# Local attention: ScalarE's copy of the values placed before or behind four exponentials

## The diff under test

In ScalarE's step, the copy of the values of an odd block is issued before the four exponentials and no longer behind them. Copy and exponentials, their waits and their signals stay as they are, and so do the orders of the other engines. An even block has no such copy.

```diff
                         if project and blk % 2 == 0:
                             squares(g, t)
+                        if project and blk % 2:
+                            keep_values(g, par, t)
                         ex = staged(*now, blk, 7)
                         if ex:
                             weights(ex[0], ex[2])
-                        if project and blk % 2:
-                            keep_values(g, par, t)
                         wt = staged(*now, blk, 9)
                         if wt:
                             turned_weights(wt[0], wt[2])
```

## The program it belongs to

```python
x = x + _L0_attn_ref(_layernorm(x), ...)   # linear attention, a scan
x = x + _L0_ffn_ref(_layernorm(x), ...)    # 8 experts, top 2
x = x + _L1_attn_ref(_layernorm(x), ...)   # retention
x = x + _L1_ffn_ref(_layernorm(x), ...)    # 2 local-attention layers
...
def _layer(x, ...):
    q, k, v = jnp.split(shift_token(x) @ wqkv, 3, axis=-1)
    q, k = rotary_xpos(l2norm(q) * qs, l2norm(k) * ksc)
    o = local_attention(q, k, v)            # softmax(q k + mask) v by windows
    x = x + o @ wo
    ...                                     # layer norm, gated feed-forward
```

## The kernel as it stood

| What | Value |
|---|---|
| Time, median of 3 runs | 1552.15 us |
| Profiled execution: own time, span | 1555.41 us, 1553.5 us |
| PE busy | 1245.3 us, 80% |
| DVE busy | 1116.3 us, 72% |
| ACT busy | 874.5 us, 56% |
| POOL busy | 819.6 us, 53% |
| Exponentials (L1861), ACT | 198.6 us, 512 times, 390 ns each |
| Idle on ACT before them | 60.8 us |
| Turns (L1739), PE | 82.5 us, 512 times, 287 ns each |
| Idle on PE before them | 82.5 us, of which 81.4 ended by the copy into VA |

### Its profile

How to read it: one execution, slowest core, us unless ns; L and a number is a source line. 1 busy time by engine, 2 the same in 40 slices (tenths; PEclk the granted TensorE clock), 3 DMA queues, 4 the chain that set the end, 5 groups by cost and what they waited for, 6 DMA issues and landing times. The chain is left out here.

```text
span 1553.5 us, 26326 instructions
## 1 busy us (share of the span) xinstructions
PE 1245.3 (80%) x7828; PEld 820.7 (53%) x7828; DVE 1116.3 (72%) x2560; ACT 874.5 (56%) x2259; POOL 819.6 (53%) x760
## 2 busy tenths in 40 slices
PE   6889999865719994896788888867968888888796
PEld 3333333354508883343566666654646666666464
DVE  1299999848809984566788787844668878788464
ACT  5623333234406561574777777756547777777564
POOL 0063353245754665313566665667556656666663
PEclk9899999957959997797899999998979999999999
DMA  3700000031121223001000000000000000000001
GB/s 113 249 1 0 1 0 1 0 110 39 49 88 36 69 72 129 29 1 50 1 2 2 1 0 1 0 2 0 1 21 1 2 3 1 1 1 0 2 0 55
DMA packets 35030, 44.06 MB, mean 28 GB/s; under 512 B 5620, under 2 KB 24977, under 8 KB 34912
## 3 DMA queue, kind: packets, MB, share of 16 engines
q1 hardware_dynamic: 30304, 34.27, 6.9%
q0 software_dynamic: 4608, 8.47, 1.7%
HBM read 22.65 MB, written 21.12 MB: 28 GB/s over the span
## 5 line engine op out<-in xcount | busy, mean ns | idle before, releaser
L1648 POOL TENSOR_TENSOR W<-W,rden 128x512 f32<-128x512 f32 x128 | 133.1, 1040 | 210.1 <-DVE rden L1954 210.1
L1861 ACT ACTIVATE W<-W,nm 128x128 f32<-128x128 f32 x512 | 198.6, 390 | 60.8 <-DVE nm L1947 60.8
L1924 DVE TENSOR_TENSOR R<-bank,tab 128x1024 f32<-128x1024 f32 x128 | 151.9, 1221 | 56.4 <-ACT sq L1829 55.8
L1633 POOL TENSOR_TENSOR R<-R 128x512 f32<-128x512 f32 x128 | 161.4, 1282 | 38.5 <-DVE R L1924 38.2
L1947 DVE CUSTOM_DVE_ANT_0 W<-bank,mask_q,rn 128x128 f32<-128x128 f32 x512 | 149.7, 348 | 38.9 <-PE bank L1755 33.0
L1739 PE MATMUL bank<-ident,R 128*128 128x128 f32 x512 | 82.5, 287 | 82.5 <-ACT VA L1853 81.4
L1829 ACT ACTIVATE sq<-bank 128x512 f32<-128x512 f32 x128 | 76.2, 597 | 92.1 <-PE bank L1711 87.8
L1194 POOL DMA_INDIRECT expert_rows<-Yt,xin x80 | 82.6, 1032 | 67.6 <-DVE Yt L1167 49.6
L1739 PEld LDWEIGHTS bank<-ident,R 128*128 128x128 f32 x512 | 58.3, 144 | 99.4 <-ACT VA L1853 82.9
L616 DVE TENSOR_TENSOR_SCAN S<-beta,U 128x512 f32<-128x512 f32 x64 | 100.1, 1584 | 0.0
L1861 ACT ACTIVATION_READ_ACCUMULATOR W<-W,nm 128x1 f32 x512 | 96.4, 188 | 0.0
(11 more groups left out here) (308 smaller groups left out, 3512.3 us busy)
## 6 DMA issues: line engine op xcount, KB each, us to landing
expert_slots<-empty SPq DMA_DIRECT2D x8, 650.0 KB, 6.4
xin<-expert_slots SPq DMA_DIRECT2D x8, 650.0 KB, 4.0
expert_rows<-empty SPq DMA_DIRECT2D x8, 512.0 KB, 6.7
pair_rows<-expert_rows SPq DMA_DIRECT2D x16, 256.0 KB, 4.2
expert_raw<-w1e_dram SPq DMA_DIRECT2D x9, 256.0 KB, 2.8
expert_raw<-w2e_dram SPq DMA_DIRECT2D x9, 256.0 KB, 2.9
tok<-x_dram SPq DMA_DIRECT2D x8, 256.0 KB, 4.6
out_dram<-tok_out SPq DMA_DIRECT2D x8, 256.0 KB, 3.6
```

The source lines that it names most:

```text
L1633: nc.gpsimd.tensor_tensor(halves[:, :, 0, :, z, :], halves[:, :, 0, :, z, :], halves[:, :, 1, :, 1 - z, :], ALU.add).then_inc(summed, 1)
L1648: nc.gpsimd.tensor_tensor(x, x, scale.to_broadcast([P, 4, P]), ALU.mult).then_inc(scaled, 1)
L1861: m = nc.scalar.activation(x, x, ACT.Exp, scale=-1.0, bias=nm[:, p % RING, j:j + 1], accum_out=den[:, p % RING, j:j + 1])
L1924: nc.vector.tensor_tensor(R[:, i, qk, :, :].rearrange("p c (h d) -> p c h d", d=DH), x, y.to_broadcast([P, 2, HEADS, DH]), ALU.mult).then_ ...
```

## Expected

The prediction took TensorE's 81.4 us in 58 waits as the most that can be won. It summed 29 x 0.9 = 26 us at best, less some 10 us, to 16 us: 1536 us, range 1520 to 1549.

## On the chip

Change in run time: -3.7%.

The changed kernel takes 1496.37 us (median of 9 runs, 1493.16 to 1499.25) against 1556.21 us before in the same comparison: ratio 0.9627, 95% interval 0.9603 to 0.9652. It is 58 us faster (0.0373 x 1556.21); the forecast was 1536 us with a range of 1520 to 1549.

The account below looks back on a forecast made before the run.

Parts of the forecast that it names:

- The place: Odd blocks of the two local-attention layers: TensorE's second turn waits for ScalarE's copy behind four exponentials, 81.4 us in 58 waits.
- The forecast of 16 us: Whole kernel: 26 us at best from 29 blocks, less some 10 us, so 16 us won and 1536 us expected.
- the clock had no term: TensorE's waits in the odd blocks: priced by their length alone, 1.4 us each, with nothing for the granted clock.
- the copy into PT of their own block: Block without output product: weighted values follow this copy, which ends at 904.3, and start about 904.4 instead of 905.51, 1.1 us.
- the gain of a block: Odd block without output product: 1.1 us earlier weighted values less some 0.2 us for VectorE, leaving 0.9 us.
- new waits and layer ends: Across the attention layers: these were expected to take some 10 us from the 26 us gain.
- the most that could be won: TensorE's second turn in odd blocks: its 81.4 us in 58 waits were taken as the limit of the gain.
- VectorE give back 0.2 us: Block without output product: VectorE, busy nearly throughout after the weighted values start, takes some 0.2 us off the 1.1 us.
- Half the blocks win next to nothing: 29 blocks behind an output product: exponentials 1.2 us later, PT 0.6 us later, weighted values wait for PT, about nothing won.

## Review

### Why the prediction was right in direction and too small

**The place was right.** A layer works in blocks; in the odd ones, which hold a tile's values, the forecast said that TensorE's second turn of rows waits for ScalarE's copy of the values, which stood behind four exponentials (81.4 us in 58 waits), and that the move ends this. It did: no turn waits for the copy any more, and the kernel went from 1556.21 to 1496.37 us. That this wait is the main cause is shown by the run that kept the new order but held the turn back until the exponentials were done: 1560.42 us against 1553.78 us for the kernel before, the whole gain lost. What the end of the wait is worth falls in two shares of the 58.9 us by which the two attention layers shorten: 23.4 us are the clock's, as a kernel with the order of before and the wait filled shows, and 35.5 us the rest, the order's. The forecast of 16 us had nothing for the first and less than half of the second. Three of its steps failed: the clock had no term; the weighted values were thought to wait for the copy into PT of their own block, which made the gain of a block 0.9 and not 1.3 us; and 10 us were taken off for new waits and layer ends, where the first tiles of the layers and the loop's turns won 14.9 us. ScalarE's queue is taken in order; the Trainium skill, "PSUM — Partial Sum Buffer", section "Engine vs sequencer instructions", calls it strictly first in, first out. The trace agrees: before, the copy ran at 903.70 although its values were done at 901.46.

**The clock was missing from the sum: 24 us.** The forecast counted waiting time at one speed, called the 81.4 us of waits the most that could be won, and had no term for the clock. In the kernel before, TensorE's granted clock fell from 2.4 to 1.2 GHz soon after many of these waits and slowed the next tile's products. Before, timeline of TensorE:

```profile
919.84 0.60 PE L1739 MATMUL bank<-ident,R 128*128 128x128 f32 x4
922.35 0.66 PE L1739 MATMUL bank<-ident,R 128*128 128x128 f32 x4 [1.90 <-ACT VA L1853]
...
924.90 0.63 PE L1711 MATMUL bank<-wqkv_hi,hs_lo 128*128 128x512 f32 x1
...
930.95 0.39 PE L1720 MATMUL bank<-wqkv_hi,hs_lo 128*128 128x512 f32 x1
```

Before, windows over the same stretch (the granted clock is the third number from the end of a line, 0.50 is 1.2 GHz):

```profile
921.00:922.00 1.00, 0.00 (x0) 0.00 (x0) 1.00 (x2) 1.00 (x6) 1.00 (x2) 1.00 0.00 0
...
924.00:925.00 1.00, 1.00 (x10) 0.79 (x7) 1.00 (x9) 0.18 (x1) 1.00 (x2) 0.50 0.00 0
925.00:926.00 1.00, 1.00 (x4) 0.81 (x3) 0.32 (x1) 0.00 (x1) 0.94 (x1) 0.50 0.00 0
926.00:927.00 1.00, 1.00 (x3) 0.65 (x3) 0.29 (x1) 0.59 (x1) 0.84 (x2) 0.50 0.00 0
...
928.00:929.00 1.00, 1.00 (x6) 0.87 (x6) 1.00 (x1) 1.00 (x7) 0.00 (x0) 1.00 0.00 0
```

A wait of 1.90 us, then products of 0.63 us at half the clock where the same shape takes 0.39 us at the full one. Tiles with an output product took 9.26 us at full clock and 9.9 to 10.8 us in 12 of 22 cases. After the change, three tiles in a row:

```profile
884.70:894.06 9.36, 8.72 (x89) 6.74 (x89) 8.75 (x34) 7.20 (x26) 7.51 (x9) 1.00 0.00 1
894.06:901.51 7.45, 6.81 (x81) 5.30 (x81) 6.48 (x19) 7.21 (x26) 4.75 (x5) 1.00 0.00 0
901.51:911.24 9.73, 8.73 (x90) 6.75 (x90) 8.58 (x28) 7.25 (x26) 7.08 (x8) 1.00 0.00 1
```

The size was measured by itself: with the order of before, and ten idle products put into the long wait, the copy came no sooner, the clock stayed at 1.00 in all but two of 46 steady tiles, those behind the first eight of a layer (before, 12 of 22 tiles with output product alone were met by a fall), and the kernel took 1529.62 us against 1553.78 us. The Trainium skill, "TensorE: Matmul & The Clock Gate", section "A second HAM failure mode: psum-queue depth-cycling", tells of a kernel in which short idle times between groups of products let the clock swing between its two levels; the rows here show such swings.

**The gain of a tile without output product was 1.3 us, not 0.9.** The forecast let the weighted values wait for the copy into PT of the same block, and VectorE give back 0.2 us. The step that failed is the first: they use the PT of the block before, and after the change they began at 900.20 while the block's own copy into PT began at 900.40. TensorE lost its 2.0 us wait and got one of 0.64 us, for the copy of the turned rows into QK ahead of the next projection; the tile fell from 8.74 to 7.45 us (26.2 us in 20 such tiles, from the kernel with the filled wait to the changed one, so at the same clock). A loss to VectorE wasn't seen: after the change it idled 0.94 us ahead of the tile's rotation, until the squares were there.

**Half the blocks win next to nothing: right at full clock, by another path.** Behind an output product the values come after the exponentials could start, and the forecast let the weighted values wait there for the copy into PT. They don't: they began at 909.93, before that copy (910.13). The turn's wait for the copy into VA, 0.69 us before, gave way to one of 0.64 us for the copy into QK, and in one such tile after the change TensorE also waited 0.36 us ahead of the output product. Before, the wait that ended:

```profile
913.59 0.66 PE L1739 MATMUL bank<-ident,R 128*128 128x128 f32 x4 [0.69 <-ACT VA L1853]
```

At full clock such a tile took 9.26 us before and 9.36 or 9.71 us after, 5.6 us more in 22 of them. So a pair of tiles, one of each kind, won some 1.0 us where the forecast had 0.9: near by luck, since the gain of the one was too small and the loss of the other was put at nothing. Against 1553.78 us before, moving the copy in the blocks without output product alone gave 1503.56 us, most of the gain. Moving it behind output products alone gave 1537.22 us, 17 us less, which is more than nothing: such a tile fell to 9.10 us, and in the one execution traced fewer were met by a fall of the clock (9 of 22, not 12).

**The 10 us taken off for new waits and layer ends weren't there.** New waits came, but they are inside the tile lengths above. The layers' ends cost nothing: the stretch between the layers stayed (132.9 and 132.7 us), and the first eight tiles of the layers won as well. From the kernel with the filled wait to the changed one the layers shorten by 35.5 us (552.2 to 516.7, by tile starts): 9.4 us in the first eight tiles of both layers together, 20.6 us in the pairs (26.2 - 5.6), and 5.5 us in the four tiles at the turn of the loop over chunks. Forecast for all of this were 26 - 10 = 16 us. How much of the 9.4 us is still the clock's isn't shown: over the first eight tiles of layer 1 it stood at 0.85 with the wait filled and at 0.89 after the change. With the 23.4 us that the layers shorten from before to the filled wait (575.6 to 552.2), that is the 58.9 us by which they shortened.

### What to carry to other kernels

A wait of TensorE for a bank costs more than its own length where the granted clock falls behind it (24 us here): look at the clock tile by tile, and price the wait at both speeds. In an in-order queue, put the short copy that frees a bank ahead of long work that nobody needs at once, and check which block's data each consumer takes before adding a new wait to the sum. Filling a wait with idle products separates the clock's share from that of the order.

### What the runs showed of the hardware that was not expected

The clock fell behind waits of about 1.9 us between stretches in which TensorE was busy, down to 0.50 in three 1 us windows in a row, and came back by itself while TensorE was busy. It didn't fall behind each of them: before the change a wait of 1.99 us at 904.33 was followed by a tile of 9.27 us at a clock of 1.00, and 10 of 22 steady tiles with output product took 9.25 to 9.53 us. With the turn held back the waits summed to 102.5 us, more than before, and yet its mean clock was 0.922 against 0.911. Which waits bring a fall and which don't stays open.
